# An attention and expert layer: a projection as split products, a router in four products, context loads in thirds

## The edit

The output projection is split like the other fp32r products: `wo` and the transposed attention output get a hi part and a lo part, and three fp32r products per half of the contraction replace one fp32 product. The router weights' hi and lo lie side by side (`rws_hl`), so that four products per pair replace six; VectorE adds the two halves into `lg` ahead of the maximum. The logits of pairs 0 and 1 move to the bank `ptb[0]`, which the transposed probabilities use. Transposed context items load in three parts in place of two (a third and two thirds before). Expert 0's second half loads behind all context rows, in two pieces. The splits of expert weight chunks 2 to 7 move later, some VectorE operations of the start are reordered, the values of pair 1 are projected with those of pairs 2 and 3 behind the new keys' scores, and six warm-up products are issued in place of nine.

```diff
-WARM = 9
+WARM = 6
-        logit_cols = [tail[0:PT, 3 * P:3 * P + E]] * 2 + [mb[0:PT, 0:E], mb[0:PT, E:2 * E]]
+        logit_cols = [ptb[0][0:PT, 0:2 * E]] * 2 + [mb[0:PT, 0:2 * E], mb[0:PT, 2 * E:4 * E]]
...
             if item < B:
-                return slice(0, KD * SC), slice(KD * SC, KD * KV)
+                return [slice(j * KD * SC, (j + 1) * KD * SC) for j in range(SB)]
...
             load_first(0)
             for part in range(SB):
                 for b in (4, 5):
                     load_rows(b, part)
-            load_first(1)
             for part in range(SB):
                 for b in (6, 7):
                     load_rows(b, part)
+            load_first(1)
+            load_first(2)
...
# ScalarE
+                if m == 1:
+                    act.wait_ge(wo_in, 16)
+                    act.copy(wo_hi[:, :, :], wo[:, :, :]).then_inc(wo_hi_ready, 1)
...
-            for u in range(2, IC):
-                split_hi(u)
...
             router_exp(1)
             act.activation(idle[0:PT, :], rt[0:PT, 0, 1:2], ACT.Silu)
-            split_hi(IC)
-            split_hi(IC + 1)
+            for u in range(2, IC):
+                split_hi(u)
...
             silu(0)
             router_rows_to_sbuf(0)
             full_rows_to_sbuf(0)
-            split_hi(IC + 2)
+            split_hi(IC)
             silu(1)
             weights_to_sbuf(0, wb_early, EARLY, 1)
-            split_hi(IC + 3)
+            split_hi(IC + 1)
...
             silu(7)
+            split_hi(IC + 2)
             weights_to_sbuf(0, wb_ps[:, LATE], LATE, 2)
...
             weights_to_sbuf(1, wb_ps, ALL, 3)
+            split_hi(IC + 3)
# VectorE
             def router_max(r):
                 dve.wait_ge(logit_ps, r + 1)
-                dve.tensor_reduce(rt[0:PT, r, 0:1], logit_cols[r], AXX, ALU.max, negate=True).then_inc(rmax_ready, 1)
+                link(dve.tensor_reduce(lg[0:PT, r, :], logit_cols[r].rearrange("q (a e) -> q e a", a=2), AXX, ALU.add))
+                dve.tensor_reduce(rt[0:PT, r, 0:1], lg[0:PT, r, :], AXX, ALU.max, negate=True).then_inc(rmax_ready, 1)
...
+            def attention_lo(o):
+                dve.wait_ge(oT_ready, o + 1)
+                dve.tensor_tensor(oT_lo.rearrange("p k (h s) -> p k h s", h=2), queries(mb[:, 0:D]),
+                                  oT_hi[:, :, :].bitcast(F32).rearrange("p k (h s) -> p k h s", h=2),
+                                  ALU.subtract).then_inc(oT_lo_ready, 1)
...
             router_weights(1, 2)
-            split_lo(IC)
-            split_lo(IC + 1)
+            for u in range(2, IC):
+                split_lo(u)
+            attention_lo(PAIRS - 1)
             gated(0)
...
# TensorE
             def logits(r):
...
-                n = 0
+                if r == 0:
+                    pe.wait_ge(pt_act, 2 * PAIRS - 3)
+                c, out = slice(r * PT, (r + 1) * PT), logit_cols[r]
+                mm(out, x2hi[:, 0, c], rws_hl[:, 0, :], start=True, stop=False, skip_group_check=True)
                 for k in range(KD):
-                    for xx, w in ((x2hi, rws_hi), (x2lo, rws_hi), (x2hi, rws_lo)):
-                        ins = mm(logit_cols[r], xx[:, k, r * PT:(r + 1) * PT], w[:, k, :], start=n == 0,
-                                 stop=n == 3 * KD - 1)
-                        n += 1
+                    mm(out[:, 0:E], x2lo[:, k, c], rws_hl[:, k, 0:E], start=False, stop=False, skip_group_check=True)
+                ins = mm(out, x2hi[:, 1, c], rws_hl[:, 1, :], start=False, stop=True, skip_group_check=True)
...
             def output_projection(x):
                 if x == 0:
-                    pe.wait_ge(wo_in, 16)
+                    pe.wait_ge(wo_lo_ready, 1)
                 pe.wait_ge(oT_ready, x + 1)
-                for k in range(KD):
-                    ins = mm(mb[0:PT, D:2 * D], oT[:, k, :], wp[:, 3, k, :], start=k == 0, stop=k == KD - 1)
+                pe.wait_ge(oT_lo_ready, x + 1)
+                n = 0
+                for o, w in ((oT_hi, wo_hi), (oT_hi, wo_lo), (oT_lo, wo_hi)):
+                    for k in range(KD):
+                        ins = mm(mb[0:PT, D:2 * D], o[:, k, :], w[:, k, :], start=n == 0, stop=n == 3 * KD - 1)
+                        n += 1
...
                     output_projection(x)
                     pe.wait_ge(x2lo_ready, x)
-                if 0 <= r:
-                    pe.wait_ge(rexp_done, r + 1)
                 for k in range(KD):
...
                 if n == 0:
-                    project_values(1)
+                    for i in range(1, PAIRS):
+                        project_values(i)
...
+                    if 0 <= r and j == 0:
+                        pe.wait_ge(rmax_ready, r + 1)
```

More of the change, by code:

```diff
@@ L128, in build @@
         vn = sb("vn", [P, PAIRS, D])
-        wp = sb("wp", [P, 4, KD, D])
+        with nc.sbuf_tensor("wq", [P, KD, D], F32) as wq:
+            pass
+        wo_hi = sb("wo_hi", [P, KD, D], F32R)
+        with nc.sbuf_tensor("wo", [P, KD, D], F32) as wo:
+            pass
+        wo_lo = sb("wo_lo", [P, KD, D], F32R)
+        wkv = sb("wkv", [P, 2, KD, D])
         rws = sb("rws", [P, KD, E])
@@ L134, in build @@
         on = sb("on", [P, D])
-        oT = sb("oT", [P, KD, PT])
-        rws_hi = sb("rws_hi", [P, KD, E], F32R)
-        rws_lo = sb("rws_lo", [P, KD, E], F32R)
+        oT_hi = sb("oT_hi", [P, KD, PT], F32R)
+        oT_lo = sb("oT_lo", [P, KD, PT], F32R)
+        rws_hl = sb("rws_hl", [P, KD, 2 * E], F32R)
+        lg = sb("lg", [P, PAIRS, E])
         x2hi = sb("x2hi", [P, KD, TOK], F32R)
@@ L183, in build @@
         rws_ready = sem("rws_ready")
-        first_in = [sem(f"first_in_{part}") for part in range(2)]
-        ring_in = [[sem(f"ring_in{i}_{part}") for part in range(2)] for i in range(TSLOTS)]
+        first_in = [sem(f"first_in_{piece}") for piece in range(3)]
+        wo_hi_ready, wo_lo_ready, oT_lo_ready = sem("wo_hi_ready"), sem("wo_lo_ready"), sem("oT_lo_ready")
+        ring_in = [[sem(f"ring_in{i}_{part}") for part in range(SB)] for i in range(TSLOTS)]
         rows_in = [[sem(f"rows_in{i}_{part}") for part in range(SB)] for i in range(NSLOTS)]
@@ L238, in weights_arrived @@
             if e == 0:
-                eng.wait_ge(first_in[part], 16)
+                eng.wait_ge(first_in[max(0, u - 1)], 16)
             else:
@@ L293, in _ @@
         def _(sp):
-            sp.dma_start(wp[:, 0, :, :], wproj[:, 0]).then_inc(wq_in, 16)
+            sp.dma_start(wq[:, :, :], wproj[:, 0]).then_inc(wq_in, 16)
             sp.dma_start(x0[:, :, :], x).then_inc(x_in, 16)
@@ L317, in load_weight_rows, with load_first @@
                 sp.dma_start(wbs[e], one).then_inc(wb_in[e - 2], 16)
-            def load_first(part):
-                c = ring_parts(B)[part]
-                sp.dma_start(first[:, c], wffn[0][:, c]).then_inc(first_in[part], 16)
+            def load_first(piece):
+                c = (slice(0, 2 * CCOLS), slice(2 * CCOLS, 3 * CCOLS), slice(3 * CCOLS, WCOLS))[piece]
+                sp.dma_start(first[:, c], wffn[0][:, c]).then_inc(first_in[piece], 16)
             def load_expert(e, part):
@@ L331, in load_expert @@
                 load_ring(item, wffn[e], part)
-            for part in range(2):
+            for part in range(SB):
                 for b in (0, 1):
                     load_columns(b, part)
-            sp.dma_start(wp[:, 1:3, :, :], wproj[:, 1:3]).then_inc(wp_in, 16)
-            for part in range(2):
+            sp.dma_start(wkv[:, :, :, :], wproj[:, 1:3]).then_inc(wp_in, 16)
+            for part in range(SB):
                 load_columns(2, part)
@@ L343, in _ @@
             load_rows(0, 1)
-            for part in range(2):
+            for part in range(SB):
                 load_columns(3, part)
-            sp.dma_start(wp[:, 3, :, :], wproj[:, 3]).then_inc(wo_in, 16)
+            sp.dma_start(wo[:, :, :], wproj[:, 3]).then_inc(wo_in, 16)
             sp.dma_start(rws[:, :, :], rw).then_inc(rw_in, 16)
@@ L438, in _ @@
             for w in range(2):
-                act.copy(kvhi[:, w], wp[:, 1 + w]).then_inc(kvhi_ready, 1)
+                act.copy(kvhi[:, w], wkv[:, w]).then_inc(kvhi_ready, 1)
             act.wait_ge(k_ps, 1)
@@ L448, in router_exp @@
                 act.wait_ge(rmax_ready, min(r, 2) + 1)
-                act.activation(pr[0:PT, r, :], logit_cols[r], ACT.Exp, bias=rt[0:PT, r, 0:1],
+                act.activation(pr[0:PT, r, :], lg[0:PT, r, :], ACT.Exp, bias=rt[0:PT, r, 0:1],
                                accum_out=rt[0:PT, r, 1:2]).then_inc(rexp_done, 1)
@@ L455, in attention_to_sbuf @@
                     act.wait_ge(wo_ps, o)
-                act.copy(oT.rearrange("p k (h s) -> p k h s", h=2), queries(mb[:, 0:D])).then_inc(oT_ready, 1)
+                act.copy(oT_hi.rearrange("p k (h s) -> p k h s", h=2), queries(mb[:, 0:D])).then_inc(oT_ready, 1)
             for m in range(PAIRS):
                 n, o, x, r = m, m - 1, m - 2, m - 3
+                if m == 1:
```

(63 more changed lines are left out.)

## What the kernel has to compute

```python
q, k_new, v_new = ln(x) @ wq.T, ln(x) @ wk.T, ln(x) @ wv.T        # x: (8, 56, 256)
k, v = concat([ctx, k_new]), concat([ctx, v_new])                 # ctx: (8, 1500, 256), used for k and v
x = x + softmax(q @ k.T / 16) @ v @ wo.T
t = ln(x).reshape(448, 256)
w = top_p(softmax(t @ router_w.T), 0.9)                           # (448, 8)
for e in range(8):                                                # gate, up: 512 x 256, down: 256 x 512
    out += (silu(t @ gate[e].T) * (t @ up[e].T)) @ down[e].T * w[:, e:e + 1]
return x + out
```

## The kernel as it stood

| what | value |
|---|---|
| time, median of three runs | 208.06 us (207.19 to 209.06) |
| the profiled execution's own time | 207.66 us |
| its span | 205.9 us |
| TensorE busy | 198.1 us (96%) |
| VectorE busy | 132.8 us (65%) |
| ScalarE busy | 91.1 us (44%) |
| warm-up products on TensorE (L850) | from 1.78 us, for 4.21 us |
| read from memory | 39.03 MB |
| time of the packets on the transfer queue q1 | 64.0% of 16 engines' span |

### Its profile

How to read it: one execution, slowest core, us unless ns; L and a number is a source line. 1 busy time by engine, 2 the same in 40 slices (tenths; PEclk the granted TensorE clock), 3 DMA queues, 4 the chain that set the end, 5 groups by cost and what they waited for, 6 DMA issues and landing times.

```text
span 205.9 us, 3353 instructions
## 1 busy us (share of the span) xinstructions
PE 198.1 (96%) x1211; PEld 162.9 (79%) x1211; DVE 132.8 (65%) x302; ACT 91.1 (44%) x189; POOL 5.1 (2%) x16
## 2 busy tenths in 40 slices
PE   6999999999999999999999999999999999999991
PEld 6855745636547768999899999999999999999980
DVE  0567433247468787977558787878778787877532
ACT  2333534305335556583453545445453636353330
POOL 7200000000000000000000000000000000000000
PEclk9999999999999999999999999999999999999998
DMA  4999999999999999100989494591899600000003
GB/s 141 420 412 414 410 407 379 409 416 419 409 408 410 412 416 417 79 5 2 29 211 149 69 272 21 171 170 11 287 60 28 22 2 3 0 0 0 3 0 89
DMA packets 10143, 41.08 MB, mean 200 GB/s; under 512 B 1232, under 2 KB 2448, under 8 KB 10128
## 3 DMA queue, kind: packets, MB, share of 16 engines
q1 hardware_dynamic: 9888, 40.64, 64.0%
q10 hardware_dynamic: 240, 0.23, 0.4%
HBM read 39.03 MB, written 0.46 MB: 192 GB/s over the span
## 4 chain that ended last, share of the span: by engine, by line
PE 85%; DMA 5%; DVE 4%; ACT 2%; issue 1%; SPq 0%; POOL 0%; DVEq 0%; POOLq 0%
PE scores L938 30%; PE ptb L974 18%; PE ob L938 8%; PE ob L1024 8%; PE scores L1053 6%; DMA first<-wffn 5%; PE tail L850 2%; PE ptb L842 1%; PE scores L842 1%; DVE mx L705 1%; ACT probs L472 1%; PE mb L1013 1%; DVE wlo L673 1%; PE tail L1076 1%; PE ptb L868 1%
## 5 line engine op out<-in xcount | busy, mean ns | idle before, releaser
L500 ACT CAST hhi<-rows 128x448 fp32r<-128x448 f32 (+1 forms) x33 | 18.2, 555 | 51.3 <-DVE rows L773 44.9
L779 DVE TENSOR_TENSOR hlo<-rows,hhi 128x448 fp32r<-128x448 f32 (+1 forms) x33 | 20.1, 611 | 21.2 <-ACT hhi L500 21.1
L938 PE MATMUL scores<-x2hi,whi 128*128 128x448 f32 (+1 forms) x116 | 30.5, 344 | 0.2 <-issue 0.2
L938 PE MATMUL scores<-x2lo,whi 128*128 128x448 f32 (+1 forms) x116 | 29.9, 339 | 0.0
L938 PE MATMUL scores<-x2hi,wlo 128*128 128x448 f32 (+1 forms) x116 | 29.7, 337 | 0.0
L673 DVE TENSOR_TENSOR wlo<-ring,whi 128x768 fp32r<-128x768 f32 x28 | 26.7, 957 | 3.2 <-ACT whi L420 0.7
L974 PE MATMUL ptb<-hhi,wlo 128*128 128x448 f32 (+1 forms) x70 | 24.0, 343 | 0.0
L974 PE MATMUL ptb<-hhi,whi 128*128 128x448 f32 (+1 forms) x70 | 23.9, 342 | 0.0
L974 PE MATMUL ptb<-hlo,whi 128*128 128x448 f32 (+1 forms) x70 | 23.9, 342 | 0.0
L420 ACT CAST whi<-ring 128x768 fp32r<-128x768 f32 x28 | 23.2, 831 | 1.0 <-DMA ring<-wffn 1.0
L938 PEld LDWEIGHTS scores<-x2hi,whi 128*128 128x128 f32 x116 | 20.3, 188 | 2.2 <-issue 0.5
(11 more groups left out here) (187 smaller groups left out, 255.0 us busy)
## 6 DMA issues: line engine op xcount, KB each, us to landing
rows<-ctx_n SPq DMA_DIRECT2D x24, 512.0 KB, 13.9
ring<-wffn SPq DMA_DIRECT2D x14, 768.0 KB, 13.2
ring<-ctx_t SPq DMA_DIRECT2D x8, 1000.0 KB, 10.4
ring<-ctx_t SPq DMA_DIRECT2D x8, 500.0 KB, 7.8
first<-wffn SPq DMA_DIRECT2D x2, 768.0 KB, 14.2
rows<-w32T SPq DMA_DIRECT2D x6, 224.0 KB, 11.5
wp<-wproj SPq DMA_DIRECT2D x2, 256.0 KB, 7.4
x<-xp SPq DMA_DIRECT2D x1, 512.0 KB, 5.3
```

The lines of the kernel that those rows point to most:

```text
L500: act.copy(hhi[b % 2][:, t], hid[b % 2][:, t]).then_inc(hhi_done, 1)
L779: dve.tensor_tensor(hlo[b % 2][:, t], hid[b % 2][:, t], hhi[b % 2][:, t].bitcast(F32), ALU.subtract).then_inc(hlo_done, 1)
L938: ins = mm(dst, w[k], xx[:, k, t], start=n == 0, stop=n == 3 * KD - 1)
```

## Timing with the edit

Run time stayed within half a per cent, down by 0.41%.

| | before | after |
|---|---|---|
| time, median of 20 runs each | 207.71 us | 206.76 us |
| ratio after / before (95% interval) | | 0.9959 (0.9940 to 0.9978) |
| the profiled execution's own time | 207.66 us | 207.18 us |
| its span | 205.9 us | 205.4 us |

The account below looks back on a forecast made before the run. TensorE was taken to bound the kernel: waits 0.9, shorter products 1.7 and start 0.5 sum to 3.1 us, less 0.3 and 0.3 us, leaving about 2.5 us; predicted 205.5 us, range 203.8 to 207.8 us.

Parts of the forecast that it names:

- the start: Ahead of the tokens' transposes: three fewer warm-up products bring at most 0.5 us; past that the tokens' transfer sets the start.
- the output projection: Four projections, each six fp32r products of 0.7 us instead of 0.96 us, save 1.0 us; 0.3 us off for the last.
- The removed wait for the router's exponential: At the last pair's new-key scores: TensorE no longer waits 0.5 us for the router's exponential.
- the later splits: Expert 0's and expert 1's weights are split nearer to their products: 0.3 us taken off the gain.
- The logits: Router logits: two fewer products of 0.09 us in each of four pairs save 0.7 us.
- The transposes of the first probabilities: They wait 0.4 us for ScalarE; two more value projections ahead of them cover that wait.
- The way to the other side: Among the first hidden products TensorE waits for VectorE, over 3 us in all; time then about 209 us.

## Afterwards

### Why the prediction was wrong

The forecast was 205.5 us, faster by 2.5 us, and the direction was right: 206.76 us against 207.71 us, a ratio of 0.9959 (0.9940 to 0.9978). So 1.55 us are missing. The step that failed is the first one: TensorE bounds the kernel, so "a product that is taken from TensorE shortens the span by about its own length, as long as the shorter walk does not run into VectorE or the transfers". The forecast put the waits for transfers at nothing, and in the changed kernel TensorE runs into them.

**The main cause.** In the kernel before, the last context rows of the third of four pairs (pair 2) land at 64.8 us, and TensorE wants them at 65.7 us: it lies 0.9 us behind the transfer queue, which is full from 5 to 82 us. With the change TensorE has less work ahead of that point, uses up these 0.9 us and waits for the rows: 0.2 to 0.3 us in the profiled executions with the split projection, 0.6 us in one with the projection in fp32 that began its scores earlier. The point isn't fixed in time, since later loads wait for buffers that TensorE's scores free: counted from the first scores, the rows land 0.6 us sooner with the change (52.8 us behind them in place of 53.4). So 1.34 us was gained from the first scores to these rows, 0.8 us out of the distance and 0.6 us by the rows' own move; what more was saved ahead of them went into the wait.

What this costs shows with 512 KB of the rows left unloaded: the changed kernel with nine warm-up products took 206.03 in place of 206.77 us (ratios to before of 0.9919, 0.9904 to 0.9935, and 0.9956, 0.9941 to 0.9972), and TensorE no longer waits for rows. That is 0.74 us, about half of what is missing; the traces place 0.45 us of it at the rows. The other half lies in terms of the sum that brought less than forecast when they were run by themselves, the start and the output projection above all; they are told below. The kernel before gains 0.5 us by the same load less (0.9971, 0.9957 to 0.9986), because its waits for expert weights shrink. So the transfers are a bound of both kernels, at different places, and without this load in either the change is still worth only 0.6 us (with six warm-up products, 206.97 to 206.35 us) to 1.1 us (with nine, by the ratios), not 2.5 us.

The profile before hinted at it: the transfers were busy in every slice from 5 to 82 us, and a piece of the chain that ended last, 11.15 us long, was a transfer. The forecast read the list of TensorE's waits, in which no transfer stood, and took that for distance. That 206.76 us lies between the forecast's bounds is owed to their width, not to this mechanism.

**The removed wait for the router's exponential (forecast 0.5 us).** The wait is gone, but moved alone into the kernel before it gave 207.54 us against 207.72 us, a ratio of 0.9992 (0.9975 to 1.0009). There ScalarE waited 1.6 us for expert 1's first half ahead of the last pair's normalization, and TensorE 0.4 us for ScalarE. In the whole change the splits of expert 1 lie later, and ScalarE has no such wait in the trace. That the later splits are what lets the gain through is read from the traces, not run by itself. The forecast had charged them with a loss of 0.3 us; the traces show no wait for them.

**The output projection (forecast 1.0 us, less 0.3 us).** Six fp32r products take 0.80 us, not 0.7, against 0.96 us. That is 0.16 us for each of the first three, not 0.25, and two of these three lie ahead of pair 2's rows, where the wait for the rows takes savings back. At the last one TensorE now waits 0.3 us for the lo part, and that stretch is 0.15 us longer than before. With the projection put back to fp32 and nine warm-up products the kernel took 206.50 us (ratio 0.9949, 0.9933 to 0.9965); with the split products 206.77 us (0.9956, 0.9941 to 0.9972). No gain of the term can be seen.

**The logits (forecast 0.7 us).** Those of pairs 2 and 3 together go from 1.09 to 0.72 us (86.92 to 87.64 us), as forecast, and nothing comes of it: TensorE then waits 0.2 us for the router's weights, which VectorE ends at 93.33 us, behind a table load of 1.28 us on ScalarE and the comparisons, and the four transposes behind that wait take 0.54 us in place of 0.38. From attention's last transposes to the output's the account gives +0.15 us. The first two pairs save 0.2 us each as forecast; one of them lies ahead of pair 2's rows.

**The transposes of the first probabilities (forecast 0.4 us).** The stretch from the first scores to pair 1's scores is 0.51 us shorter. The forecast holds here: the wait of 0.4 us fell to one of 0.2 us for a copy of the values, and a wait of 0.3 us at the keys went, which it hadn't counted.

**The start (forecast 0.5 us).** With six in place of nine warm-up products the ratio is 0.9959 against 0.9956 in the changed kernel, and 1.0015 (0.9992 to 1.0037) in the kernel before. No gain can be seen in either. The forecast took the landing of the tokens as the only bound and left out that the next products can run slower: in the profiled executions of the change and of the kernel before, the mean of the query weights (four products on TensorE ahead of the tokens' transposes) took 2.08 us in place of 1.18. And where the start was quick, the warm-up made no difference: scores began at 11.07 us with nine (projection in fp32) and at 11.20 us with six (one load less), both bound by the tokens' landing.

**The way to the other side** that was named, VectorE as the new bound among the first hidden products, didn't come: the stretch from the router's second rows to the output's transposes is 106.70 us, after 106.55 us in the kernel before.

### What to carry to other kernels

A list of waits without a transfer doesn't say how far the transfers are: for a load near the critical work, add issue time and time to landing, and set it against the start of its first reader. Savings ahead of it bring that difference (here 0.9 us) and what the load itself moves up (here 0.6 us), and no more. Two engines that run side by side at their limits, here TensorE and a full transfer queue up to 82 us, must both get lighter. And price a product's removal at the next point where another chain joins, not at its own length.

### What the runs showed of the hardware

TensorE's first products after the warm-up ran at one of two paces, and which one, and for how long, differed between executions of kernels that start with the same code. Of the mean's four equal products (256 columns, fp32) most took 634 ns in some executions and 379 ns in others. Behind six warm-up products and an idle time of 0.8 us the mean took 2.08 us in two profiled executions and 1.13 us in a third; behind nine products without a gap it took 0.9 to 1.7 us. The rows of the kernel after show the granted clock at 1.00, the upper of the two levels (2.4 GHz), in all of this stretch (from and to, their length, busy us and count of PE, PEld, DVE, ACT and POOL, granted clock, share and GB/s of the transfers):

```profile
6.00:7.00 1.00, 1.00 (x4) 0.73 (x4) 0.00 (x0) 0.00 (x0) 0.64 (x1) 1.00 1.01 412
7.00:8.00 1.00, 1.00 (x6) 0.80 (x5) 0.26 (x1) 0.00 (x0) 0.00 (x0) 1.00 1.02 416
```

But its transposes of the tokens take 0.19 us each in the chain (0.75 us for four) and 394 ns as single records; in the kernel before it is 0.10 us each in the chain and 258 ns. The granted clock doesn't show this change of pace; that it is the lower level (1.2 GHz) would fit, but isn't shown. The Trainium skill, "TensorE: Matmul & The Clock Gate", section "Part 1: The HAM clock gate", says that TensorE's clock is at half rate by default, that activity releases it, and that the count of slow first products differs from run to run. The two paces and their change from execution to execution agree with that; the granted clock of the rows doesn't show it.

In the kernel before the transfers moved 407 to 420 GB/s in fourteen of the fifteen slices between 5 and 82 us, and 379 in one (the row of the page, one number for a slice of 5.15 us):

```profile
GB/s 141 420 412 414 410 407 379 409 416 419 409 408 410 412 416 417 79 5 2 29 211 149 69 272 21 171 170 11 287 60 28 22 2 3 0 0 0 3 0 89
```

Pair 2's last load of rows, 512 KB, landed 15.1 to 16.1 us after its issue in the executions with all loads, behind what was queued ahead of it.
